# Where the causal mask of the diagonal score tiles is added: TensorE or VectorE

**Trace summary.** One profiled execution on the slowest core, in us unless ns is written; L12 is line 12 of the kernel. 1 busy time (PEld: TensorE's weight loads), 2 busy tenths in 40 slices (PEclk: granted clock), 3 DMA queues, 4 the chain that ended last, 5 costly groups with the idle time before them and its releaser, 6 DMA issues. The chain is left out here.

```text
span 3538.4 us, 52610 instructions
## 1 busy us (share of the span) xinstructions
PE 3451.3 (98%) x19536; PEld 2122.0 (60%) x19536; DVE 2304.0 (65%) x4925; ACT 1740.3 (49%) x3363; POOL 1580.4 (45%) x597
## 2 busy tenths in 40 slices
PE   7999999999998899999999999999999999999799
PEld 5887887887886454554545554554545555554387
DVE  6554554555454777777777777777787787787122
ACT  4333333333332256666656665666566566566511
POOL 1212111221213255565565565565565565565644
PEclk9999999999999799999999999999999999999899
DMA  5343244234324813313313313313313313300277
GB/s 158 111 134 90 90 126 119 84 101 128 105 84 114 153 40 73 82 40 72 82 40 72 82 40 73 81 40 72 82 40 72 82 40 72 73 10 10 75 249 267
DMA packets 219744, 314.60 MB, mean 89 GB/s; under 512 B 17632, under 2 KB 84192, under 8 KB 219488
## 3 DMA queue, kind: packets, MB, share of 16 engines
q1 hardware_dynamic: 211040, 294.46, 32.2%
q10 hardware_dynamic: 8448, 16.78, 1.3%
HBM read 176.43 MB, written 134.22 MB: 88 GB/s over the span
## 5 line engine op out<-in xcount | busy, mean ns | idle before, releaser
L744 ACT ACTIVATE probs<-scores_t 128x512 f32<-128x512 f32 (+3 forms) x2560 | 1228.7, 534 | 903.5 <-PE scores_t L856 451.1
L723 POOL TENSOR_TENSOR probs<-probs 128x2048 f32<-128x2048 f32 (+1 forms) x320 | 1184.2, 3701 | 916.2 <-ACT probs L744 916.2
L789 DVE TENSOR_REDUCE m_part<-scores 128x1 f32<-128x512 f32 x1536 | 954.6, 681 | 199.5 <-PE scores L842 194.8
L842 PE MATMUL scores<-k_stack,q_stack 96*128 96x512 f32 (+2 forms) x2560 | 1031.0, 407 | 27.9 <-DMA v_group<-v_all 18.5
L856 PE MATMUL scores_t<-q_stack,k_stack 97*128 97x512 f32 (+2 forms) x2560 | 1003.0, 397 | 7.8 <-DMA q_stack<-m_row 4.6
L856 PEld LDWEIGHTS scores_t<-q_stack,k_stack 97*128 97x128 f32 x2560 | 484.8, 190 | 552.0 <-ACT probs L744 279.9
L794 DVE CUSTOM_DVE_ANT_0 junk<-scores,tri 128x128 f32<-128x128 f32 (+3 forms) x1024 | 466.2, 489 | 275.7 <-PE scores L842 261.6
L870 PE MATMUL o_ps<-probs,v_group 128*32 128x512 f32 (+3 forms) x5120 | 601.4, 542 | 0.4 <-ACT probs L744 0.4
L842 PEld LDWEIGHTS scores<-k_stack,q_stack 96*128 96x128 f32 x2560 | 502.1, 197 | 101.2 <-DVE m_part L789 25.1
L210 POOL TENSOR_TENSOR x_block<-x_block,bias 128x512 f32<-128x512 f32 x68 | 137.5, 2050 | 626.9 <-DVE xn L328 626.9
L464 PE MATMUL ring<-a_hi,w_hi 128*128 128x512 f32 x768 | 304.7, 397 | 8.1 <-DVE f_out L438 3.0
(11 more groups left out here) (86 smaller groups left out, 3319.7 us busy)
## 6 DMA issues: line engine op xcount, KB each, us to landing
q_stack<-q_hi SPq DMA_DIRECT2D x128, 256.0 KB, 4.6
k_stack<-k_hi SPq DMA_DIRECT2D x128, 256.0 KB, 6.4
x_block<-in_x SPq DMA_DIRECT2D x17, 1024.0 KB, 6.5
q_hi<-st_hi SPq DMA_DIRECT2D x64, 256.0 KB, 2.6
q_lo<-st_lo SPq DMA_DIRECT2D x64, 256.0 KB, 3.3
k_hi<-st_hi SPq DMA_DIRECT2D x64, 256.0 KB, 3.4
k_lo<-st_lo SPq DMA_DIRECT2D x64, 256.0 KB, 4.3
v_all<-v_st SPq DMA_DIRECT2D x64, 256.0 KB, 2.3
```

Of the source, the lines that this page charges most:

```text
L723: nc.gpsimd.tensor_tensor(even[:, :, col:], even[:, :, col:], odd[:, :, col:], ALU.add)\
L744: nc.scalar.activation(pr[x % NPR][:, h, col:], sT[(x * HG + h) % NS][:, col:], ACT.Exp, scale=SCALE).then_inc(ex_done, 1)
L789: nc.vector.tensor_reduce(dst, mx[s][:], AX_X, ALU.max).then_inc(mx_freed, 1)
L842: nc.tensor.matmul(dst[:, 0:w], qs[g % 2][0:QK_ROWS, h, q0:q0 + P], ks[g % 2][0:QK_ROWS, h, c * BLK:c * BLK + w], start=True, stop=True)\
```

**Old kernel.**

| | before |
|---|---|
| time, median of 3 runs | 3542.84 us (3540.8 to 3545.89) |
| the profiled execution's own time | 3540.08 us |
| its span in the profile | 3538.4 us |
| TensorE, matmuls | 3451.3 us busy, 98% of the span |
| TensorE, weight loads (beside the matmuls) | 2122.0 us, 60% |
| VectorE | 2304.0 us, 65% |
| ScalarE | 1740.3 us, 49% |
| GpSimd | 1580.4 us, 45% |
| mean granted clock of TensorE | 0.989 |

**Task.**

```python
scores = jnp.einsum('bhqd,bhkd->bhqk', q, k)
causal = jnp.tril(jnp.ones((seq_len, seq_len), dtype=bool))
scores = jnp.where(causal, scores, -jnp.inf)
attn = jax.nn.softmax(scores / np.sqrt(HEAD_DIM), axis=-1)
ctx = jnp.einsum('bhqk,bhkd->bhqd', attn, v)
```

**Modification.** The second product on TensorE goes. A triangle of 0 and -1e30 in float32 is kept in SBUF, and VectorE adds it in place to the 128 diagonal columns of the score bank, at the place in its program just ahead of the takes of the same slot. The exponential of a diagonal tile waits for that sum instead of for the product.

```diff
+    DIAG = {}
+    for x in range(NX_STEP):
+        g, j, kt, n = step(x)
+        if kt >= j * TT:
+            DIAG[x] = len(DIAG)
...
-        ident_b = sb("ident_b", [P, P], BF16)
-        tri_b = sb("tri_b", [P, P], BF16)
+        tri_t = sb("tri_t", [P, P])
...
+        diag_masked = sem("diag_masked")
...
                     for h in heads:
-                        act.wait_ge(qk_done, x * HG + h + 1)
+                        if x in DIAG:
+                            act.wait_ge(diag_masked, DIAG[x] * HG + h + 1)
+                        else:
+                            act.wait_ge(qk_done, x * HG + h + 1)
                         nc.scalar.activation(pr[x % NPR][:, h, col:], sT[(x * HG + h) % NS][:, col:],
                                              ACT.Exp, scale=SCALE).then_inc(ex_done, 1)
...
+                def mask(x, h):
+                    g, j, kt, n = step(x)
+                    d = (kt - j * TT) * P
+                    dve.wait_ge(qk_done, x * HG + h + 1)
+                    block = sT[(x * HG + h) % NS][:, d:d + P]
+                    nc.vector.tensor_tensor(block, block, tri_t[:], ALU.add).then_inc(diag_masked, 1)
...
                 for x in range(END):
                     for h in range(HG):
+                        if x in DIAG:
+                            mask(x, h)
                         if x < NX_STEP:
                             for e in PLACES[x * HG + h]:
                                 take(e)
...
                     col = min(max(kt - j * TT, 0) * P, BLK - 2 * P)
-                    last = nc.tensor.matmul(dst[:, col:], ks[g % 2][0:QK_ROWS + 1, h, kt * P:(kt + 1) * P],
-                                            qs[g % 2][0:QK_ROWS + 1, h, j * BLK + col:(j + 1) * BLK],
-                                            start=True, stop=True)
-                    if kt >= j * TT:
-
-                        d = (kt - j * TT) * P
-                        last = nc.tensor.matmul(dst[:, d:d + P], ident_b[:], tri_b[:], start=False, stop=True,
-                                                skip_group_check=True)
-                    last.then_inc(qk_done, 1)
+                    nc.tensor.matmul(dst[:, col:], ks[g % 2][0:QK_ROWS + 1, h, kt * P:(kt + 1) * P],
+                                     qs[g % 2][0:QK_ROWS + 1, h, j * BLK + col:(j + 1) * BLK],
+                                     start=True, stop=True).then_inc(qk_done, 1)
```

More of the change, by code:

```diff
@@ L699, in _ @@
                 nc.gpsimd.memset(tri[:], 0.0).then_inc(cst0, 1)
[L700 to L705, removed]
+                nc.gpsimd.memset(tri_t[:], 0.0).then_inc(cst0, 1)
+                pool.wait_ge(cst0, 3)
+                nc.gpsimd.affine_select(out=tri_t[:], in_=tri_t[:], compare_op=ALU.is_ge, fill=MASKED, base=0,
                                         pattern=[[1, P]], channel_multiplier=-1).then_inc(cst, 1)
@@ L710, in _ @@
                                         fill=MASKED, base=0, pattern=[[-1, P]], channel_multiplier=1).then_inc(cst, 1)
-                pool.wait_ge(cst, 5)
+                pool.wait_ge(cst, 4)
                 for s in range(2):
@@ L768, in _ @@
             def _(dve):
-                dve.wait_ge(cst, 5)
+                dve.wait_ge(cst, 4)
                 def take(e):
@@ L820, in _ @@
             def _(pe):
-                pe.wait_ge(cst, 5)
+                pe.wait_ge(cst, 4)
                 def entry(e):
```

**Effect.** The edit cost 0.9% of the run time.

The changed kernel takes 3574.97 us (3574.59 to 3579.81) against 3544.36 us (3540.8 to 3546.54, four runs) of the kernel before: a ratio of 1.009, 95% interval 1.0073 to 1.0108. It is 30.6 us slower; the forecast of 3570 us and its direction hold, but several of its terms do not, as the runs show.

The account below looks back on a forecast made before the run. TensorE was taken to set the pace overall, VectorE in diagonal steps with full takes. Terms of +55 us, -41 us and +15 to +20 us made about +30 us, giving 3570 us, range 3450 to 3650 us.

Parts of the forecast that it names:

- direction: Whole kernel: predicted slower with chance 0.56, faster 0.36, within 0.2% 0.08.
- the premise: Diagonal steps: VectorE, with a quarter of its time free on average, becomes the pacing engine where takes are full.
- what the removed product is worth: Mask product on TensorE: 0.12 us between neighbouring scores, 1024 times, 123 us less on TensorE.
- which steps lose: Diagonal steps: about 154 with full takes lose 0.36 us each, +55 us; the other 102 gain, -41 us.
- A step with four full takes: Diagonal step on VectorE: four sums and four takes of 0.68 us need 3.88 us, 0.36 us longer than now.
- The 3.52 us of a step now: Attention before the change: average step time, expected to fall to about 3.03 us on TensorE without the mask.
- Steps with narrow takes: The other 102 diagonal steps: VectorE needs 2.3 us, so each gains some 0.4 us, -41 us.
- the later exponential: Diagonal steps: sum behind a take delays the last exponential and product with v; +15 to +20 us including reciprocals.
- The way that was named as strongest to the other side: Three banks spread VectorE's work into neighbouring steps; TensorE sheds most of its 123 us, ending near 3440 us; faster 0.36.

**Why the prediction was right on the whole, and wrong in its terms.**

**The main cause.** The product on TensorE was worth 70.6 us: with neither product nor sum the kernel took 3475.48 us, against 3546.1 us before in the same set of runs. The sum on VectorE costs 99.5 us: with it the kernel took 3574.97 us. The difference is the measured loss of 30.6 us, but for the spread between two sets of runs. The clock is not its cause: in groups 2 to 16 of the two traces, where TensorE's granted clock was at its higher level all but 3.4 us, the attention became 26.5 us longer (1989.8 to 2016.3 us). The sum costs more than the product because every diagonal tile now passes through two engines in turn, score, sum, exponential, with three score banks to run ahead in, and because in part of the steps VectorE is filled by sums, takes and reciprocals. Either way the fourth head's sum comes late, its exponential after it, and the product with v, which needs all four exponentials of a step, waits. With the change it starts 0.05 us behind the fourth exponential in 14 of the 16 diagonal steps of a group (medians of groups 2 to 15); in the kernel before it starts 0.3 us or more behind it in all 16.

Two runs separate the two causes. With the full sum done on VectorE, but on another tile, so that no exponential waits for it, the kernel took 3546.55 us, 71 us over no mask; this sum delays the takes behind it, and TensorE waits for their banks instead. With a sum of one column, which the exponential waits for, it took 3519.08 us, 44 us over no mask. The two do not simply add up to 99.5 us: the sum of one column still loads VectorE, and where both act on a step, only the later path can count. By steps, the change cost over no mask 2.42 us a group in the first two diagonal steps of blocks 1 to 3 and 3.67 us in the other ten diagonal steps, an estimated 39 and 59 us over 16 groups.

**Where the chain decides.** In the first two diagonal steps of the blocks 1 to 3 VectorE had time free even with the change (4.15 of 21.26 us a group). There the sum that no exponential waits for cost 0.30 us a group over no mask, the change 2.42 us. In the first diagonal step of block 3, a bank of the third head is held, from the start of its score to the end of its exponential, for 1.13 us without a mask, 1.33 us with the one-column sum and 1.47 us with the full sum; the score that reuses it starts 1.18, 1.38 and 1.52 us after the first (medians of 13 groups). It follows the bank by 0.05 us each time, so 0.34 us more of holding put the next score 0.34 us later. The step as a whole grew by 0.42 us, from 3.53 over 3.82 to 3.95 us. That is what the fourth head's way from the start of its score to the end of its exponential grew by, from 1.17 over 1.45 to 1.59 us, and the product with v follows it by 0.05 or 0.06 us in all three. So both waits bind there, and the one for the fourth exponential ends last. In the kernel before the bank was held for 1.21 us and reused after 1.48 us, and the product with v came 0.30 us behind the fourth exponential: both were in time, because the second product lengthened TensorE's stream and hardly the way to the exponential.

**Where the load decides.** In the other ten diagonal steps of a group the sum that no exponential waits for cost 3.70 us over no mask, the change 3.67 us. VectorE is full in those of them that lost most. One group's four steps of block 0, and its last diagonal step of block 1, first before, then after the change (us, then busy us of TensorE, its weight loads, VectorE, ScalarE, GpSimd):

```profile
2275.86:2288.94 13.08, 13.08 (x96) 6.65 (x95) 10.16 (x19) 7.65 (x19) 4.48 (x3) 1.00 0.65 138
2312.26:2315.47 3.21, 2.94 (x20) 1.55 (x19) 3.21 (x9) 1.74 (x5) 1.83 (x2) 1.00 0.33 103
```

```profile
2293.99:2307.38 13.39, 12.68 (x82) 6.47 (x82) 13.32 (x35) 7.92 (x19) 4.76 (x2) 1.00 0.55 128
2330.84:2334.80 3.96, 3.03 (x17) 1.51 (x17) 3.96 (x13) 1.17 (x5) 0.95 (x1) 1.00 0.46 127
```

In block 0 VectorE had 2.92 us free, and the sixteen sums filled it; the last diagonal step of block 1 was VectorE's already, and four sums made it 0.75 us longer. The third diagonal steps of blocks 2 and 3, where VectorE kept 1.36 and 0.87 us free, lost only 0.18 and 0.20 us over no mask. The timeline of the changed kernel in such a stretch, the third diagonal step of block 1 and the one after it:

```profile
2330.08 0.29 DVE L814 TENSOR_TENSOR scores_t<-scores_t,tri_t 128x128 f32<-128x128 f32 x1
...
2330.28 0.68 DVE L800 CUSTOM_DVE_ANT_0 junk<-scores,tri 128x512 f32<-128x512 f32 x1
...
2330.89 0.29 DVE L814 TENSOR_TENSOR scores_t<-scores_t,tri_t 128x128 f32<-128x128 f32 x1
...
2331.69 0.29 DVE L814 TENSOR_TENSOR scores_t<-scores_t,tri_t 128x128 f32<-128x128 f32 x1
...
2332.50 0.95 DVE L832 RECIPROCAL s_sb<-s_sb 128x128 f32<-128x128 f32 x1
...
2333.37 0.27 DVE L814 TENSOR_TENSOR scores_t<-scores_t,tri_t 128x128 f32<-128x128 f32 x1
...
2333.68 0.28 ACT L750 ACTIVATE probs<-scores_t 128x128 f32<-128x128 f32 x1 [1.38 <-DVE scores_t L814]
```

Sum follows sum by 0.81 us, a sum and a take of 512 columns; then a reciprocal of 0.95 us stands in between, and an exponential waits 1.38 us. In the kernel with no mask that last diagonal step of block 1 took 3.25 us. The sum does not pass what stands ahead of it in VectorE's order. The Trainium skill, "PSUM — Partial Sum Buffer", section "Engine vs sequencer instructions", says that VectorE's queue is strictly first in, first out; the trace agrees, a score that ended at 2325.73 in the changed kernel having got its sum at 2326.18, behind a take.

**Right: the direction, the time and the premise.** It was forecast that VectorE, with time free on average, would set the pace in part of the diagonal steps, and that the time would be 3570 us; it was 3574.97. VectorE did set the pace in block 0 and in the last diagonal step of block 1, as shown above.

**Wrong: what the removed product is worth.** It was put at 0.12 us each, 123 us, as the distance of two scores with and without it. The run with no mask gave 70.6 us, 0.07 us each. The distance was read rightly: in the first diagonal step of block 0 four heads shrank from 3.79 to 3.32 us. But in most other diagonal steps less came of it, since TensorE then runs into the next wait. In the first two of blocks 1 to 3 the product was worth 1.73 us a group instead of 2.88 (24 products of 0.12 us); the first of block 1 and of block 3 run into the bank there (held 1.13 us, reused after 1.18 us). In the other ten it was worth 2.36 us instead of 4.80, and in the last of block 1, where VectorE is full without any sum, nothing. What stopped each of the other steps was not traced.

**Wrong: which steps lose.** A step with four full takes was put at 3.88 us on VectorE, 0.36 us longer than now, from the durations 0.68 and 0.29 us. In a stream a sum costs 0.20 to 0.21 us and a take of 512 columns 0.61 us, since the next instruction starts before the last one ends: 3.2 us a step. Over the whole program VectorE's busy time rose by 187.8 us, not by the 294 us of the durations. The 3.52 us of a step now were off, too: they are 2250 us over 640 steps, and that stretch holds some 97 us outside the steps; 133.26 us for the 40 steps of a group make 3.33 us. And 154 of the 256 diagonal steps were counted as full, by the share among all takes, while by the kernel's order only the four steps of block 0 have four full takes, and the last ones of blocks 1 and 3 have two; with the masked takes of 512 columns, which are as long, it is half of all takes in diagonal steps. In block 0, where all takes are full, the four diagonal steps went from 13.08 to 13.38 us in all (means of groups 2 to 15), 0.08 us a step. The Trainium skill, "Vector Engine (DVE) Microarchitecture Reference", section "5.2 Measured stream behaviour on trn2", gives 1.04 ns a column and some 75 ns an instruction once queued; by it 128 columns are an estimated 208 ns and 512 columns 608 ns, and the trace agrees. Steps with narrow takes were to gain 0.4 us each. The first two diagonal steps of blocks 1 to 3, mostly such, lost 0.12 us each instead (20.57 to 21.26 us for six): here the step that failed was to let VectorE's free time stand for the sum being free, when its length lies on the way from the score to the product with v. The other ten lost 0.13 us each (32.79 to 34.10 us).

**Undersized: the later exponential.** It was named rightly, as the wait of the product with v, but given 15 to 20 us together with the reciprocals. With a sum of one column, which is mostly chain but still 161 ns of work, the kernel lost 44 us against no mask, an estimated 26 us of it (1.63 us a group) in the first two diagonal steps of blocks 1 to 3, where VectorE had time free. So the forecast total, +30 us, came out of a gain and costs that were each sized wrongly; that they added up to the measured 30.6 us was luck.

**The way that was named as strongest to the other side**, that VectorE's work spreads into neighbouring steps so that the time ends near 3440 us, did not happen: not even the kernel with no mask came there (3475.48 us). TensorE's scores waited longer for an exponential to free their bank, 435 us against 257 before (1250 to 3250 us); whether more than three banks would have allowed it, no run shows.

**What stays open.** The first group of heads became 7.1 us longer (163.5 to 170.6 us), more than four times as much as a later one, but this can't be put down to the change: TensorE was at the lower level of its clock, 1.2 GHz, for 14 us of it in the trace before, for 39 us with the change, and for 31 us with no mask, where the group took 163.5 us, too. In its first ten steps VectorE has two to three takes a slot; neither share was isolated. With the sums ahead of the takes from the second group on, the first group, whose program is then as in the changed kernel, took 174.0 us, 44 us of them at the lower level. How the 99.5 us divide into chain and load within a step is bounded by the two runs, not measured.

**What to carry to other kernels.**

Before an operation goes from the busiest engine to an idler one between a producer and a consumer, find the buffers that the tile lives in and the instruction that waits for the last tile: here 0.34 us more of holding in a ring of three put the next score 0.34 us later, and 0.42 us more on the way of a step's last head put the product that waits for it 0.42 us later. Look at the receiving engine's program in the very steps that get the work (takes of 0.61 us and a reciprocal of 0.94 us stood in its way), not at its share of the span; and cost a short instruction by the distance of starts in a stream for the engine's load, but by its whole duration where another engine waits for it. A removed instruction is worth less than its time in the stream if the next wait stands close behind it: 70 us here of 123.

**What the runs showed of the hardware that was not expected.**

An in-place float32 sum on VectorE in PSUM has a high floor: 161 ns for one column, 293 ns for 128. Narrowing it by 127 columns takes 132 ns away, about 1.04 ns a column.

In the first 70 us of the exponentials (1180 to 1250 us) the mean granted clock of TensorE was 0.90 in the trace before and 0.72 in the trace of the change: it stayed longer at 1.2 GHz of its two levels. In both it had been at 0.50 in the 30 us before (busy for 19.7 and 19.9 us), behind a wait of 18 us for the load of v. That the change keeps it low is not shown: over 13 runs of the kernel before, the mean granted clock of a run lay between 0.985 and 0.989 and its time between 3540.2 and 3549.1 us, the longer ones at the lower clock, and its trace is of a run at 0.989, that of the change of one at 0.985.
